# A selective-scan sandwich kernel: filler matmuls ahead of x_proj of batches 2 and 3, three B products made earlier, single stages and both ends reordered

**Trace summary.** One profiled execution on the slowest core, in us unless ns is written; L12 is line 12 of the kernel. 1 busy time (PEld: TensorE's weight loads), 2 busy tenths in 40 slices (PEclk: granted clock), 3 DMA queues, 4 the chain that ended last, 5 costly groups with the idle time before them and its releaser, 6 DMA issues.

```text
span 900.3 us, 9229 instructions
## 1 busy us (share of the span) xinstructions
PE 826.5 (92%) x2450; PEld 399.1 (44%) x2450; DVE 875.7 (97%) x928; ACT 717.4 (80%) x1222; POOL 842.6 (94%) x410
## 2 busy tenths in 40 slices
PE   8987988999999999999999999999999999978996
PEld 5433434444444534444353444535344453533443
DVE  6998899999999999999999999999999999999997
ACT  5887778878887888888888888887888788877774
POOL 2998799998999999999999999999999999999993
PEclk9998999999999999999999999999999999999999
DMA  4645444544544545555455544454544444555421
GB/s 129 220 161 181 141 146 151 186 155 164 177 163 160 174 155 192 159 175 167 152 180 174 189 165 152 147 189 163 173 164 166 153 166 160 177 157 170 159 70 36
DMA packets 55798, 144.40 MB, mean 160 GB/s; under 512 B 5146, under 2 KB 22594, under 8 KB 55746
## 3 DMA queue, kind: packets, MB, share of 16 engines
q1 hardware_dynamic: 54098, 143.78, 48.3%
q10 hardware_dynamic: 1648, 0.03, 0.1%
HBM read 138.55 MB, written 5.24 MB: 160 GB/s over the span
## 4 chain that ended last, share of the span: by engine, by line
DVE 41%; issue 23%; POOL 14%; ACT 13%; PE 7%; DMA 2%; DVEq 0%; POOLq 0%; ACTq 0%; SPq 0%
DVE h L890 26%; POOL prod L413 9%; DVE dbu L784 9%; ACT da L717 3%; PE y_acc L1067 3%; POOL dbu L424 2%; ACT hn L524 2%; ACT L540 2%; ACT dt L493 2%; DVE bn L774 1%; DVE yg L795 1%; DMA bc<-bc_scratch 1%; PE misc L1151 1%; POOL dtu L432 1%; ACT L544 1%
## 5 line engine op out<-in xcount | busy, mean ns | idle before, releaser
L413 POOL TENSOR_TENSOR prod<-h,bc 128x1024 f32<-128x1024 f32 x254 | 596.6, 2378 | 36.4 <-DVE h L890 34.9
L890 DVE TENSOR_TENSOR_SCAN h<-da,dbu 128x512 f32<-128x512 f32 x512 | 593.4, 1202 | 11.6 <-ACT da L717 10.5
L1067 PE MATMUL y_acc<-prod,ident 128*128 128x512 f32 x1024 | 481.2, 600 | 30.3 <-POOL prod L413 30.0
L717 ACT ACTIVATE da<-dt,neg_a 128x512 f32<-128x512 f32 x512 | 348.3, 686 | 144.6 <-DVE h L890 142.8
L1067 PEld LDWEIGHTS y_acc<-prod,ident 128*128 128x128 f32 x1024 | 185.8, 190 | 264.2 <-issue 181.8
L784 DVE TENSOR_TENSOR dbu<-dtu_ps,bc 128x1024 f32<-128x1024 f32 x183 | 219.1, 1198 | 0.0
L424 POOL TENSOR_TENSOR dbu<-dtu,bc 128x1024 f32<-128x1024 f32 x71 | 168.7, 2376 | 0.0
L1151 PE MATMUL misc<-hT,tap_wT 128*128 128x512 f32 (+1 forms) x240 | 115.8, 596 | 3.1 <-ACT hT L493 2.0
L1151 PEld LDWEIGHTS misc<-hT,tap_wT 128*128 128x128 f32 x240 | 44.5, 190 | 63.8 <-issue 50.3
L1104 PE MATMUL misc<-xz,xp_wT 128*128 128x512 f32 x60 | 32.1, 662 | 23.7 <-ACT gates L673 16.2
L432 POOL TENSOR_TENSOR dtu<-dt,xz 128x1024 f32<-128x1024 f32 x15 | 35.7, 2377 | 0.0
(11 more groups left out here) (183 smaller groups left out, 749.8 us busy)
## 6 DMA issues: line engine op xcount, KB each, us to landing
bc<-bc_scratch SPq DMA_DIRECT2D x127, 1024.0 KB, 5.3
xr<-in_L_attn_x SPq DMA_DIRECT2D x16, 256.0 KB, 3.1
out<-o SPq DMA_DIRECT2D x15, 256.0 KB, 5.0
bc_scratch<-low SPq DMA_DIRECT2D x16, 64.0 KB, 5.0
bc<-bc_scratch SPq DMA_DIRECT2D x1, 512.0 KB, 4.1
h<-in_L_attn_in_proj_w SPq DMA_DIRECT2D x2, 128.0 KB, 3.6
out<-v SPq DMA_DIRECT2D x2, 128.0 KB, 2.2
out_w<-in_L_attn_out_proj_w SPq DMA_DIRECT2D x1, 128.0 KB, 3.9
```

The source lines that it names most:

```text
L413: nc.gpsimd.tensor_tensor(prod[:, t % PROD_RING], h[:, t % H_RING], c_row(t), ALU.mult).then_inc(prod_made, 1)
L717: nc.scalar.activation(da[:, half], dt[:, u % 2, half], ACT.Exp, scale=neg_a[:, half, s:s + 1]).then_inc(da_made, 1)
L890: nc.vector.tensor_tensor_scan(h[:, t % H_RING, half], da[:, half], dbu[:, t % DBU_RING, half], 0.0, ALU.mult, ALU.add).then_inc(scanned, 1)
L1067: last = nc.tensor.matmul(y_acc[:, half], ident[:], prod[:, t % PROD_RING, half], start=False, stop=(s == S - 1))
```

**Starting point.**

| | before |
|---|---|
| time, median of 3 runs | 902.14 us (901.48 to 902.73) |
| profiled execution, its own time | 902.07 us |
| its span in the profile | 900.3 us |
| busy: DVE | 875.7 us, 97% |
| busy: POOL | 842.6 us, 94% |
| busy: PE | 826.5 us, 92% |
| busy: ACT | 717.4 us, 80% |
| DVE busy between 40 and 120 us | 73.98 of 80 us |
| DVE busy between 236 and 840 us | 601.02 of 604 us |
| mean granted TensorE clock | 0.991 of full |
| four 128x512 passes into y_acc (L1067) from 92.82 us, in the chain | 1.72 us |
| tanh of the last batch (L752, ACT) | 0.60 us from 891.74 |

**Task.**

```python
# x: (16, 512, 128)
h = layernorm(layernorm(x))                      # second one with ln_gamma, ln_beta
xin, z = split(h @ in_proj_w.T)                  # 256 channels each
xc = silu(causal_depthwise_conv(xin, conv_w) + conv_b)      # 4 taps
dt, Bm, Cm = split(xc @ x_proj_w.T, [8, 24])     # x_proj
dt = softplus(dt @ dt_proj_w.T + dt_proj_b)
for s in range(16):                              # states, independent of each other
    hs = scan(exp(dt * A[:, s]), dt * xc * Bm[s])           # along the 512 positions
    y += hs * Cm[s]
a = layernorm(x) + ((y + xc * D) * silu(z)) @ out_proj_w.T
x1 = x + layernorm(a)
f = layernorm(x1); before = shift_by_one(f)
r = sigmoid(mix(f, before, mu_r) @ W_r.T)
k = relu(mix(f, before, mu_k) @ W_k.T) ** 2
out = x1 + layernorm(r * (k @ W_v.T))
```

**Change tried.** It does six things. Five matmuls with no reader are put ahead of x_proj of batch 2, and two ahead of that of batch 3; they write the bank that x_proj then overwrites. VectorE makes the B products of steps 13, 23 and 27 at steps 9, 19 and 24, not two steps ahead. The scaling of the feed-forward weights (mix_scale) goes from step 13 to 26, the statistics of the input of batch 5 from step 34 to 39. In the start, VectorE takes the statistics of batch 1 ahead of the copy of the taps, and copies the turned x_proj and dt weights behind the convolution. In the end, GpSimd's products of step 253 come by halves too, VectorE adds the last product of half 0 to y_acc itself while TensorE adds that of half 1, the scaling of batch 13's last norm is ScalarE's and not VectorE's, and batch 13 is stored before batch 14.

```diff
-FIRST_MADE_AT = {0: 0, 1: 1, 2: 2, 4: 3, 5: 4, 7: 5, 9: 5}
+FIRST_MADE_AT = {0: 0, 1: 1, 2: 2, 4: 3, 5: 4, 7: 5, 9: 5, 13: 9, 23: 19, 27: 24}
+KEEP_BUSY = {2: 5, 3: 2}
...
-    ("hn", 2): (7, 1), ("log_var", 3): (6, 1), ...
+    ("hn", 2): (7, 1), ("bn_front", 5): (39, 2), ("log_var", 3): (6, 1), ...
...
-           ... ("mix_scale", 13, 1): 0}
+           ... ("mix_scale", 26, 1): 0}
...
@@ TensorE, side_work
                 u = unit_at("xproj", t, slot)
                 if u is not None:
+                    dst = bank_free("xproj", u)
+
+                    for _ in range(KEEP_BUSY.get(u, 0)):
+                        nc.tensor.matmul(dst[:], ident[:], tap_wT[:, 0], start=True, stop=True)
                     xc_ready(pe, u)
-                    dst = bank_free("xproj", u)
...
@@ VectorE, start
             nc.vector.tensor_copy(in1_wT[:], y_acc[:, 0, 0:P]).then_inc(in_x_kept, 1)
+            x_ready(dve, 1)
+            dve.wait_ge(first_hn, TILES)
+            statistics(xr[:, 1], 12, bn_front, 1)
             dve.wait_ge(taps_turned, 1)
             nc.vector.tensor_copy(tap_wT[:, 0], ...).then_inc(taps_kept, 1)
-            x_ready(dve, 1)
-            statistics(xr[:, 1], 12, bn_front, 1)
-            dve.wait_ge(bc_w_turned, 1)
-            nc.vector.tensor_copy(xp_wT[:], ...)
-            nc.vector.tensor_copy(dt_wT[0:RANK], ...).then_inc(bc_w_kept, 1)
             dve.wait_ge(first_in, 1)
             ...
+            dve.wait_ge(bc_w_turned, 1)
+            nc.vector.tensor_copy(xp_wT[:], ...)
+            nc.vector.tensor_copy(dt_wT[0:RANK], ...).then_inc(bc_w_kept, 1)
...
@@ VectorE, end
-            for half in range(HALVES):
+            for half in (1, 0):
                 dve.wait_ge(scanned, 2 * t + half + 1)
                 nc.vector.tensor_tensor(prod[:, t % PROD_RING, half], ...).then_inc(dve_last_prod, 1)
+            dve.wait_ge(last_y, 1)
+            dve.wait_ge(dve_last_prod, HALVES)
+            nc.vector.tensor_tensor(prod[:, t % PROD_RING, 0], y_acc[:, 0], prod[:, t % PROD_RING, 0], ALU.add).then_inc(last_sum, 1)
             dve.wait_ge(filled[bank_of("outproj", u - 1)], count_of("outproj", u - 1))
-            for half in range(HALVES):
-                dve.wait_ge(last_y, half + 1)
-                nc.vector.tensor_tensor(yg[:, half], y_acc[:, half], xz[:, u % XZ_RING, 1, half], ALU.mult).then_inc(last_yg, 1)
+            dve.wait_ge(last_sum, 1)
+            nc.vector.tensor_tensor(yg[:, 0], prod[:, t % PROD_RING, 0], xz[:, u % XZ_RING, 1, 0], ALU.mult).then_inc(last_yg, 1)
+            dve.wait_ge(last_y, HALVES)
+            nc.vector.tensor_tensor(yg[:, 1], y_acc[:, 1], xz[:, u % XZ_RING, 1, 1], ALU.mult).then_inc(last_yg, 1)
...
-            for j in range(TILES):
-                kept = KEPT[0] % 2
-                scaled_o = nc.vector.tensor_scalar(o[:, kept, j], o[:, kept, j], late_mean[:, 8 + j:9 + j],
-                                                   late_r[:, 8 + j:9 + j], ALU.subtract, ALU.mult)
-            scaled_o.then_inc(kept_n13, 1)
...
@@ ScalarE, end
+            act.wait_ge(kept_stats, 1)
+            nc.scalar.activation(late_lns[:, 8:12], ..., ACT.Ln, ...).then_inc(kept_ln, 1)
+            ...                                  # mean negated, Exp for 1/deviation, four shifts of 128x1
             late_point(1, 0, 4, 2)
-            late_point(2, 4, 12, 4)
+            act.wait_ge(kept_shifted, 1)
+            for j in range(TILES):
+                made = nc.scalar.activation(o[:, KEPT[0] % 2, j], o[:, KEPT[0] % 2, j], ACT.Identity,
+                                            bias=kept_shift[:, j:j + 1], scale=late_r[:, 8 + j:9 + j])
+            made.then_inc(kept_n13, 1)
+            late_point(2, 4, 8, 4)
...
@@ GpSimd, end
-            t = STEPS - 2
+            for t in (STEPS - 3, STEPS - 2):
                 ...                              # products by halves
+            pool.wait_ge(kept_n13, 1)
             pool.wait_ge(kept_n14, 1)
-            nc.gpsimd.tensor_tensor(o[:, u % 2], ...).then_inc(kept_out, 1)
-            u = KEPT[0]
-            pool.wait_ge(kept_n13, 1)
-            nc.gpsimd.tensor_tensor(o[:, u % 2], ...).then_inc(kept_out, 1)
+            for u in KEPT:
+                nc.gpsimd.tensor_tensor(o[:, u % 2], ...).then_inc(kept_out, 1)
```

More of the change, by code:

```diff
@@ L80 @@
     ("log_var", 2): (2, 1), ("rstd", 2): (3, 0), ("shift", 2): (3, 0), ("bn_front", 3): (4, 2),
-    ("hn", 2): (7, 1), ("log_var", 3): (6, 1), ("rstd", 3): (7, 0), ("shift", 3): (6, 0), ("bn_front", 4): (9, 0),
+    ("hn", 2): (7, 1), ("bn_front", 5): (39, 2), ("log_var", 3): (6, 1), ("rstd", 3): (7, 0), ("shift", 3): (6, 0), ("bn_front", 4): (9, 0),
     ("front_tr", 1): (-11, 0), ("ht", 1): (0, 1), ("conv0", 1): (-10, 0), ("conv1", 1): (-8, 0),
@@ L88 @@
 WEIGHTS = {("taps1", -12, 0): 0, ("out_w", 9, 1): 0, ("mix_w", 11, 1): 0,
-           ("taps1_out", 0, 1): 0, ("out_w_out", 10, 1): 0, ("mix_w_out", 12, 1): 0, ("mix_scale", 13, 1): 0}
+           ("taps1_out", 0, 1): 0, ("out_w_out", 10, 1): 0, ("mix_w_out", 12, 1): 0, ("mix_scale", 26, 1): 0}
 AHEAD = {name: 1 for name in ("front_tr", "ht", "conv0", "conv1", "conv_out0", "conv_out1", "xproj", "low", "dt0", "dt1", "soft",
@@ L240, in mamba_sandwich @@
         late_r = sb("late_r", [P, 20])
+        kept_mean = sb("kept_mean", [P, TILES])
+        kept_shift = sb("kept_shift", [P, TILES])
         misc = [ctx.enter_context(nc.psum_tensor(f"misc{i}", [P, L], FP32)) for i in range(2)]
@@ L259, in mamba_sandwich @@
         kept_o, kept_n13, kept_n14, kept_out = sem("kept_o"), sem("kept_n13"), sem("kept_n14"), sem("kept_out")
+        kept_stats, kept_ln, kept_rstd, kept_shifted, last_sum = (sem("kept_stats"), sem("kept_ln"), sem("kept_rstd"),
+                                                                  sem("kept_shifted"), sem("last_sum"))
         last_y, last_yg, last_attn, last_v, last_c = sem("last_y"), sem("last_yg"), sem("last_attn"), sem("last_v"), sem("last_c")
@@ L371, in _ @@
                     sp.dma_start(out_units[u], o[:, u % 2]).then_inc(out_stored[u % 2], 16)
-            for i, u in enumerate((KEPT[1], KEPT[0])):
+            for i, u in enumerate(KEPT):
                 sp.wait_ge(kept_out, i + 1)
@@ L408, in _ @@
             for t in range(FIRST, STEPS):
-                if 0 <= t < STEPS - 2:
+                if 0 <= t < STEPS - 3:
                     pool.wait_ge(scanned, 2 * t + 2)
@@ L444, in _ @@
                                             ALU.add).then_inc(out_made, 1)
-            t = STEPS - 2
-            bc_ready(pool, t)
-            pool.wait_ge(y_added, t + 1 - PROD_RING)
-            for half in range(HALVES):
-                pool.wait_ge(scanned, 2 * t + half + 1)
-                nc.gpsimd.tensor_tensor(prod[:, t % PROD_RING, half], h[:, t % H_RING, half],
-                                        bc[:, t // PER_GROUP % BC_RING, 1, t % PER_GROUP], ALU.mult).then_inc(pool_last_prod, 1)
+            for t in (STEPS - 3, STEPS - 2):
+                bc_ready(pool, t)
+                pool.wait_ge(y_added, t + 1 - PROD_RING)
+                for half in range(HALVES):
+                    pool.wait_ge(scanned, 2 * t + half + 1)
+                    nc.gpsimd.tensor_tensor(prod[:, t % PROD_RING, half], h[:, t % H_RING, half],
+                                            bc[:, t // PER_GROUP % BC_RING, 1, t % PER_GROUP], ALU.mult).then_inc(pool_last_prod, 1)
             for u in KEPT:
@@ L465, in _ @@
             scaled_o.then_inc(kept_n14, 1)
+            pool.wait_ge(kept_n13, 1)
             pool.wait_ge(kept_n14, 1)
-            nc.gpsimd.tensor_tensor(o[:, u % 2], o[:, u % 2], x1[:, u % X1_RING], ALU.add).then_inc(kept_out, 1)
-            u = KEPT[0]
-            pool.wait_ge(kept_n13, 1)
-            nc.gpsimd.tensor_tensor(o[:, u % 2], o[:, u % 2], x1[:, u % X1_RING], ALU.add).then_inc(kept_out, 1)
+            for u in KEPT:
+                nc.gpsimd.tensor_tensor(o[:, u % 2], o[:, u % 2], x1[:, u % X1_RING], ALU.add).then_inc(kept_out, 1)
         @block.scalar
@@ L735, in _ @@
             nc.scalar.preload_act_table_set(EXP_LN_SET)
-            late_point(1, 0, 4, 2)
-            late_point(2, 4, 12, 4)
+            act.wait_ge(kept_stats, 1)
+            nc.scalar.activation(late_lns[:, 8:12], late_square_sum[:, 8:12], ACT.Ln, bias=eps_col[:],
+                                 scale=1.0 / P).then_inc(kept_ln, 1)
+            nc.scalar.activation(kept_mean[:], late_mean[:, 8:12], ACT.Identity, scale=-1.0)
+            act.wait_ge(kept_ln, 1)
+            nc.scalar.activation(late_r[:, 8:12], late_lns[:, 8:12], ACT.Exp, scale=-0.5).then_inc(kept_rstd, 1)
+            act.wait_ge(kept_rstd, 1)
+            for j in range(TILES):
+                made = nc.scalar.activation(kept_shift[:, j:j + 1], kept_mean[:, j:j + 1], ACT.Identity,
+                                            scale=late_r[:, 8 + j:9 + j])
+            made.then_inc(kept_shifted, 1)
+            late_point(1, 0, 4, 2)
```

(39 more changed lines are left out.)

**Effect.** The kernel needs nearly the same time, 0.43% less.

| | before | changed | changed, second call |
|---|---|---|---|
| median | 901.81 us (6 runs) | 897.71 us (6 runs) | 896.71 us (5 runs; before 902.13) |
| ratio to before, 95% interval | | 0.9957 (0.9947 to 0.9968) | 0.9943 (0.9929 to 0.9957) |
| profiled execution: its time, span | 902.07, 900.3 | 896.4, 894.5 | 895.72, 893.9 |
| DVE busy, 40 to 120 us | 73.98 us | 77.50 us | 77.49 us |
| mean granted TensorE clock, profiled execution | 0.991 | 0.997 | 0.997 |

A forecast was written before the change was run, and what follows sets the result against it. VectorE was taken to bound the kernel, starved only at the ends and while the first batches overlap. Middle 3.3, start 0.8 and end 1.5 sum to 5.6 us, giving 896.5; with some given back, 896.9 us, range 893.8 to 900.3.

The forecast's parts named there:

- the start: Before the scans: statistics of batch 1 into a wait, two copies behind the convolution; counted as 0.8 us, not 1.4.
- the end: After the last scan: moved scaling of batch 13 (1.3 us) and a changed last sum (about 0.2), 1.5 us in all.
- the scaling of batch 13: At the end: 2.03 us on the chain move to idle ScalarE; VectorE then meets the tanh, so 1.3 us go.
- the middle: Over 40 to 120 us VectorE idles 6.0 us; fillers, early B products and moved mix_scale take 3.3 back.
- the 0.4 us to be given back: GpSimd is 94% busy and shares rings with VectorE, so 896.9 us was taken instead of 896.5.
- VectorE is the bound, and passes on what it gains: VectorE busy 601.0 of 604 us between 236 and 840; time won at the ends or first batches is passed on.
- TensorE loses its clock in front of x_proj of batch 2, and the fillers hold it: At 80 to 100 us: after 5.6 us standing, x_proj takes 3.78 us; fillers holding the clock save about 2 us.
- Five fillers take some 2.2 us: Ahead of x_proj of batch 2: five fillers, some 2.2 us, fit in TensorE's idle time.
- the last sum: At the end: a half added on VectorE, one addition replacing a matmul wait, gives about 0.2 us.
- The strongest way to be slower: Fillers miss the idle time, relocated work delays the exponentials, early B products hold the ring and stall scans: about 904.5 us.
- The misplaced-work half: Part of the slower case of about 904.5 us: the relocated work delays the exponentials.

The follow-up runs named there:

- run 30: Not a run: the words come from "they run 30 us behind it", said of the fillers and the low clock at 51 us; no measured time belongs to it.

**Why the prediction was right, and which of its terms missed.**

The forecast was 896.9 us (893.8 to 900.3), 5.2 us down. The change measured 897.71 us against 901.81, and 896.71 against 902.13 in a second call. The main cause is that VectorE no longer starves while the first batches overlap: filler matmuls keep TensorE at full clock up to x_proj of batch 2, and B products made ahead use the waits that are left. VectorE's idle time between 40 and 120 us fell from 6.0 to 2.5 us. With these two parts alone the kernel took 899.00 us, 3.1 us less than before; a shorter end gives 1.6 us more. That the sum came so near is in part luck: by the traces the start was put 0.5 us too high, the middle 0.6 too low, and the 0.4 us to be given back were not seen.

**VectorE is the bound, and passes on what it gains.** Right for the changed kernel: its lead over the kernel before, read at equal scans, was 4.19 us at step 40 and 4.20 at step 255, although 0.3 us went at step 130 and as much came in pieces before and behind it. It is not free of accidents: with the fillers alone added to the kernel before, the profiled execution lost 1.4 us at step 130, waiting for a load of rows of B and C.

**TensorE loses its clock in front of x_proj of batch 2, and the fillers hold it.** Right. Before, TensorE stood 5.6 us, and four passes took 3.78 us; changed, it stood 1.4 us and they took 1.98. Without the fillers the changed kernel had the 5.65 us gap, the granted clock at 0.50 (the 1.2 GHz level) from 88 to 92 us, 3.78 us for the passes and 900.06 us in all. "TensorE: Matmul & The Clock Gate" of the Trainium skill, section "Part 1: The HAM clock gate", says that the clock has a half and a full level and that how busy the engine has been lately decides between them. By that rule, the trace agrees: 0.50 behind the gap, 1.00 where the fillers close it.

**Five fillers take some 2.2 us.** Wrong: they take 4.45 us, since a float32 matmul of 512 columns is two recorded passes of 0.43 us, ten in all. They still fitted into the 5.6 us, with 1.4 left. The miss was on the kind side, as a gap of 3.4 us might not have held the clock; fewer fillers were not tried.

**About 3.3 us of the middle's 6.0 come back.** Nearly right in sum: VectorE idled 2.5 us of 40 to 120 us where it had idled 6.0, 3.5 less, and the lead rose by 3.9 us between steps 0 and 40. The forecast added the fillers and the products as separate terms, and by the times that is doubtful: alone the fillers gave 1.2 us and the products 0.4, together 3.1, and the excess of 1.6 us is about as large as its noise. The traces do not put it at step 22, where VectorE had stood longest, behind out_proj. There the fillers were worth 2.2 us of lead without the products and 2.3 with them, and the product of step 23, which had won 1.1 us just before, lost 0.7 us of it without the fillers and 0.6 with them. They show it mostly at steps 14 to 16, where the execution with fillers alone lost 1.7 us behind a low clock at 66 us that none of the others had. Whether that is typical of this kernel stays open.

**The start gives 0.8 us.** The step that failed. The scans start 0.26 us earlier, and in the four other traces with the new start -0.07 to 0.47 us earlier. VectorE's convolution began at 9.59 us before and at 9.31 changed, and there it waits for TensorE's input product:

```profile
9.31 0.75 DVE L863 TENSOR_SCALAR xz<-dtu_ps,conv_taps 128x512 f32<-128x512 f32 x1 [0.62 <-PE dtu_ps L1039]
```

That product ended at 9.5 us before (8.42 and 1.10), when VectorE was due at 9.59: moving 1.4 us of work off it could win 0.1. The forecast had named this limit but did not read it off. The rest of the 0.26 is that the product itself came 0.24 us earlier (8.18), which the kernel before with fillers alone, and the old start, shows as well (0.24 us of lead at step 0). In one case the new order did save: where ScalarE made the first normalized input (first_hT) at 7.11 us, the old start began the convolution only at 9.66, since VectorE had waited for the input of batch 1 ahead of its copies; the new start began it at 9.21 behind a first_hT at 7.15. But the new order has VectorE wait for the input of batch 1 ahead of the taps: 0.37 us in the changed kernel, and 1.23 us in the changed kernel without fillers, which for that began the convolution only at 9.64.

**The end gives 1.5 us.** Right, 1.6, though not as added up. Both terms came out: the last sum gave 0.23 us (0.2 forecast), and the scaling of batch 13, moved from VectorE to ScalarE, gave 1.23 (1.3 forecast), with VectorE waiting 0.7 us for the tanh. But 0.6 us of this was given back: VectorE's subtraction of the last mean, four instructions, took 1.46 us instead of 0.87, because one of GpSimd's last additions now falls on it. From the last scan to the issue of the last store are 19.2 and not 20.0 us (issued at 891.67 and 896.72 us), 0.9 less. The other 0.7 had no term in the forecast: the last stores land sooner, 1.8 against 2.2 us in the median of the two and 2.8 against 3.6 from their issue to the end of the span, and the same holds in the other traces (1.8 to 1.9 us in the four with the new end, 2.2 to 2.3 in the five with the old). Of the stores of batches 13 and 14 ahead of them, the second waited for a GpSimd addition that ended at 895.02 us before, 1.7 us ahead of the first last store, and at 890.44 changed, 1.2 ahead. Which of this makes them land sooner was not tried.

**Some is given back for GpSimd's load, 0.4 us.** Not seen in the steps: the lead is the same at steps 40 and 255. GpSimd did cost 0.6 us, at the end (above).

**The strongest way to be slower**, early products that hold the ring and stall scans, did not come true: behind each of the three the lead rose by 1.1 us. The misplaced-work half is visible but small: at step 28, behind mix_scale's new place at step 26, 0.5 us of lead is lost.

Left open: how mix_scale, batch 5's statistics and the start share the 0.7 us between the fillers with products and end (3.1 + 1.6) and the whole (5.4). The traces point at batch 5's statistics: from step 32 to 40 the changed kernel gains 0.3 us, and the one with fillers and products alone, which has them at step 34, loses 0.9. Open too: whether the two fillers of batch 3 do anything; and why the fillers alone gave only 1.2 us at the median though ten of their eleven runs had a mean clock of 0.993 or more (before: 0.989 to 0.993). One of them had 0.998 and still took 901.03 us, and only the slowest was profiled.

**What to carry to other kernels.**

Look in the granted clock for the place where TensorE falls behind a gap, and follow the wait chain behind it to the bound engine: idle time that TensorE could afford cost VectorE 2 us by way of ScalarE. Try a stall's removal and work made ahead for the bound engine together as well as alone: here they gave 1.2 and 0.4 us alone and 3.1 together. Before a trace is used to explain a median, see where its execution lies among the others: the one with the fillers alone was the slowest of eleven, 1.8 us above its median. When work is moved off an engine in a start, read when its input is ready; that instant, not the sum of the moved work, caps the gain.

**What the runs showed that was not expected.**

**The low clock moves.** In the kernel before it stood at 51, 85 and 194 us and at the very end. In the kernel before with the fillers alone it stood at 66 us in place of the first three (and at 810 us and the end), and VectorE lost 1.7 us at steps 14 to 16. The fillers cannot have moved the one at 51 us, as they run 30 us behind it, and ahead of them the edit changes only the order of two waits. At full clock there TensorE reached its next wait earlier (2.8 us for the convolution's bank and not 1.05), but that wait does not settle it either: the changed kernel without the B products waited 2.7 us at the same place and kept its full clock:

```profile
64.00:68.00 4.00, 3.36 (x8) 1.63 (x9) 4.00 (x5) 3.29 (x8) 4.00 (x3) 1.00 0.52 195
```

In the changed kernel's two traces the low clock stands only at 807 us and at the very end. The windows of the changed kernel around it:

```profile
200.00:800.00 600.00, 567.28 (x1677) 271.05 (x1675) 596.67 (x600) 498.45 (x849) 588.50 (x275) 1.00 0.49 167
800.00:820.00 20.00, 13.65 (x29) 5.25 (x30) 20.00 (x19) 15.13 (x28) 20.00 (x11) 0.91 0.49 155
```

VectorE stays at 20.00 of 20 us there, so that stretch costs nothing: here a low clock mattered only where the bound engine waited behind it.

**VectorE's subtraction slows beside GpSimd.** The timelines of the changed kernel, and then of the changed kernel with the old end, where GpSimd is done before:

```profile
887.96 2.48 POOL L474 TENSOR_TENSOR o<-o,x 128x512 f32<-128x512 f32 x2
...
889.66 1.46 DVE L994 TENSOR_SCALAR v<-v,late_bn 128x128 f32<-128x128 f32 x4
```

```profile
890.34 1.26 POOL L471 TENSOR_TENSOR o<-o,x 128x512 f32<-128x512 f32 x1 [0.16 <-DVE o L962]
...
891.87 0.87 DVE L976 TENSOR_SCALAR v<-v,late_bn 128x128 f32<-128x128 f32 x4
```

In the first, one of the four subtractions alone is slow (duration in ns, least, median and most), and it ends at 890.53 us, 0.1 us behind GpSimd's addition:

```profile
L994 DVE TENSOR_SCALAR v<-v,late_bn x4: 275/275/868, 889.7 to 890.8; 128x128 f32<-128x128 f32 x4
```

"SBUF — State Buffer" of the Trainium skill, section "SBUF: two separate sides", says that VectorE in some modes and GpSimd take a shared pair of ports as an exclusive lock for a whole instruction. By that rule, the trace agrees: the slow subtraction is the one that meets the addition, and the three behind it take 0.28 us each. The 0.6 us stand on the path of the end; the additions were not moved away to try it.

The scaling of batch 13 had met the same in the kernel before. Its fourth instruction took 1.28 us and ended at 893.68 us, 0.1 us behind a GpSimd addition that ended at 893.59. Four instructions of the same form with GpSimd idle took 0.34 us each:

```profile
L960 DVE TENSOR_SCALAR o<-o,late_bn,late_r x4: 333/414/1281, 891.6 to 892.4; 128x128 f32<-128x128 f32 x4
L944 DVE TENSOR_SCALAR f<-x,late_bn,late_r x4: 340/341/347, 887.2 to 888.0; 128x128 f32<-128x128 f32 x4
```

So some 0.9 of the 2.03 us that moved to ScalarE were a meeting with GpSimd, and the new order has a shorter one at another place.
